# A macaron layer on eight cores: the scale factors in one piece, centring in halves, two jobs moved to GpSimd, and new orders

## The chip, the cores and the metric

The kernel runs on the 8 cores of one Trainium2 chip. Each core computes 512 of the 4,096 tokens and writes only those. The metric is device time in microseconds (us) of the slowest core, the median of several executions. There is no traffic between the cores.

## The reference, cut to what matters

```python
x = x + 0.5 * ffn(layernorm(x))       # ffn: D 128 -> 512 -> 512 -> 128, weights +1 or -1 from booleans k0, k1, k2
x = x + attn(layernorm(x))            # one head, width 128
x = x + 0.5 * ffn(layernorm(x))

def ffn(x):
    h = concatenate([x, -x]); h = relu(s0 * (h @ sign(k0))) * 2
    h = relu(s1 * (h @ sign(k1))) * 2
    return s2 * (h @ sign(k2))
def attn(x):
    q, k, v = x @ Wq.T + bq, x @ Wk.T + bk, x @ Wv.T + bv
    qk = q @ k.T
    theta = 0.5 + 0.2 * sigmoid(qk) + 0.15 * tanh(qk) + 0.1 * relu(qk)
    return softmax(theta) @ v @ Wo.T + bo
```

x is (4, 1024, 128). s0, s1 and s2 are scalars that arrive as an input.

## The kernel before, in words

A core has one half of one batch entry as its queries (chunk 0, 512 tokens) and needs the other half (chunk 1) too, for keys and values. So it runs the first FFN on 1,024 tokens and the last one on 512. The work is cut into groups of 256 tokens (a pair of tiles of 128): groups 0 to 3 are the first FFN, 4 and 5 the last one, on the tokens of 0 and 1 again.

A group goes through `transpose_pair` (x turned into columns), `layer_0` (two calls `(g, p)`, four products of 256 columns each), `layer_1` (written as single steps `(i, t)` of two products each), `layer_2` (a step is two products) and `transpose_ffn`. Between layers ScalarE takes the ReLU as a rounded high part (`h1_high`, `h2_high`, L419) and VectorE the rest as a low part (`h1_low`, `h2_low`, L660), and TensorE multiplies both with the weights. `x_high` (L414) and `x_low` (L654) do the same for x. VectorE adds the result to x (`residual`, L671), takes mean and variance (`statistics` L684, `aggregate` L689), GpSimd the power of -0.5 (`token_factor`, `reciprocal_std`), and VectorE writes the normalised x (`normalise`, L694), which `transpose_keys` (L1045) turns for keys, values and queries.

The attention has eight blocks `(h, j)`: half h of the keys and query tile j. For each there are `scores` (L1054), `relu_max` (L709), two tanh on ScalarE (`tanh_half` L447, `tanh_full` L451), `shift_add` (L714), `add_full` (L719), `transpose_theta` (L1068), `exps` (L455) and `attend` (L1073, four products). The two halves of a query tile are joined by `rescale`, `denominator`, `join_halves`, `reciprocal_sum` and `attention_out`.

The weights are prepared on the chip. k0 is multiplied with a centring matrix (`centred_weights`, L984) and brought out as `w0` with the sign of s0 (`first_weights`, L402, ScalarE, in one piece). `w1` comes from k1 in four pieces t, with the sign of s1: pieces 3 and 2 on GpSimd (L360), 1 and 0 on VectorE (L628). The signs themselves are five small VectorE operations (L619 to L625) on `s_col`, the three scalars repeated on all 128 partitions by the load (L399). The absolute values are multiplied into the token factors.

Every engine's program is one straight list, with waits on semaphores written in by hand. The lists at the top (`LAYER_0`, `SCORES` and so on) hold the order of each kind of operation, and `nth` turns a place in such a list into the value waited for. PSUM's eight banks are given out by the `*_BANK` tables. TensorE begins with 40 products of zeros (`keep_warm(40, 7)`, L1079), then the first `transpose_pair`. Loads go through two queues, SyncE's (SP) and ScalarE's (ACT), in this order:

```python
SP:  x[0:2]  x[2:4]  k1[0:2]  k1[2:4]  x[4:8]  w  b  k2  bo
ACT: k0  s (as s_col, repeated on 128 partitions)
```

Of the kernel before, what the change touches and what calls it, by code (L numbers as in the profile page):

```python
# [10 lines left out]
FP8 = mybir.dt.float8e4  # L11
# [22 lines left out]
X_HIGH = [0, 1, 2, 3, 5, 4]
H1_HIGH = [(0, 1), (0, 0), (1, 0), (1, 1), (3, 1), (2, 0), (3, 0), (2, 1), (5, 1), (5, 0), (4, 1), (4, 0)]
H2_HIGH = [(0, 1), (0, 0), (1, 1), (1, 0), (3, 1), (3, 0), (2, 0), (2, 1), (5, 0), (4, 1), (4, 0), (5, 1)]
FFN_OUT = [0, 1, 3, 2, 4]
KEY_FULL = [1, 0, 3, 2]
KEY_HIGH = [1, 0, 3, 2]
QUERY_HIGH = [1, 0]  # L40
TANH_HALF = [(0, 2), (0, 3), (0, 0), (0, 1), (1, 3), (1, 2), (1, 1), (1, 0)]
TANH_FULL = [(0, 2), (0, 0), (0, 3), (0, 1), (1, 3), (1, 2), (1, 1), (1, 0)]
VALUE_OUT = [0, 1, 3, 2]
EXPS = [(0, 2), (0, 3), (0, 1), (1, 2), (0, 0), (1, 3), (1, 1), (1, 0)]
SAVES = [2, 1, 3, 0]
RESCALES = [3, 2, 1, 0]
STATISTICS = [(0, 0), (3, 0), (1, 0), (2, 0), (0, 1), (1, 1), (3, 1), (2, 1), (5, 2), (4, 2)]
AGGREGATES = [(0, 0), (3, 0), (1, 0), (2, 0), (1, 1), (0, 1), (3, 1), (2, 1), (5, 2), (4, 2)]
X_LOW = [0, 1, 3, 2, 5, 4]
MIDDLE_DVE = [1, 0]  # L50
H1_LOW = [(0, 1), (0, 0), (1, 0), (1, 1), (3, 1), (2, 0), (3, 0), (2, 1), (5, 1), (5, 0), (4, 1), (4, 0)]
H2_LOW = [(0, 1), (0, 0), (1, 1), (1, 0), (3, 1), (3, 0), (2, 0), (2, 1), (5, 0), (4, 1), (4, 0), (5, 1)]
RESIDUALS = [0, 1, 3, 2, 4]
NORMALISED = [1, 0, 3, 2]
KEY_LOW = [1, 0, 3, 2]
QUERY_LOW = [1, 0]
RELU_MAX = [(0, 2), (0, 0), (0, 3), (0, 1), (1, 3), (1, 2), (1, 1), (1, 0)]
SHIFT_ADD = [(0, 2), (0, 3), (0, 1), (1, 3), (1, 2), (0, 0), (1, 1), (1, 0)]
THETA = [(0, 2), (0, 3), (0, 1), (1, 2), (0, 0), (1, 3), (1, 1), (1, 0)]
MAXIMUM_STEPS = [3, 1, 2, 0]  # L60
DENOMINATORS = [2, 3, 1, 0]
JOINS = [2, 3, 1, 0]
RECIPROCALS = [2, 3, 1, 0]
X2 = [2, 3, 0, 1]
RESIDUAL_TILES = [(5, 1), (5, 0)]
MIDDLE_POOL = [3, 2]
TOKEN_FACTORS = [0, 3, 1, 2, 5, 4]
RECIPROCAL_STDS = [1, 0, 3, 2]
# [15 lines left out]
ATT_BANK = ((0, 1, 7, 0), (6, 3, 5, 1))
# [7 lines left out]
def macaron_kernel(nc, x, w, b, bo, k0, k1, k2, s, out):  # L92
# [10 lines left out]
    BYTE = 2.0 ** 9  # L103
# [8 lines left out]
    with ExitStack() as ctx:  # L112
        def sb(name, shape, dt=F32):
            return ctx.enter_context(nc.sbuf_tensor(name, shape, dt))
# [9 lines left out]
        b_col = sb("b_col", [P, 3, 1])  # L124
        s_col = sb("s_col", [P, 3])
# [88 lines left out]
        normalised = sem("normalised")  # L214
# [24 lines left out]
        x2_done = sem("x2_done")  # L239
        z2_ps = sem("z2_ps")  # L240
# [4 lines left out]
        middle_dve = sem("middle_dve")  # L245
# [62 lines left out]
        def _(pool):  # L308
            def constants():
                nc.gpsimd.memset(centre[:, 0, :], -1.0 / D).then_inc(const_step, 1)  # L310
                nc.gpsimd.memset(centre[:, 1, :], 1.0 / D).then_inc(const_step, 1)
                pool.wait_ge(const_step, 2)
                nc.gpsimd.affine_select(out=centre[:, 0, :], in_=centre[:, 0, :], compare_op=ALU.not_equal,
                                        fill=1.0 - 1.0 / D, base=0, pattern=[[-1, P]], channel_multiplier=1)
                nc.gpsimd.affine_select(out=centre[:, 1, :], in_=centre[:, 1, :], compare_op=ALU.not_equal,
                                        fill=1.0 / D - 1.0, base=0, pattern=[[-1, P]],
# [12 lines left out]
            def magnitudes():  # L329
                nc.gpsimd.tensor_tensor(mag[:, 0:2], s_col[:, 0:2], sign[:], ALU.mult).then_inc(mag_step, 1)  # L330
# [995 lines left out]
```

## Time and profile before

| | us |
|---|---|
| median of 3 runs | 74.77 (74.55 to 76.47) |
| profiled execution, its own time | 74.76 |
| span of its slowest core (core 3) | 73.0 |
| spans of all cores | 71.9 to 73.0 |
| TensorE busy on core 3 | 65.7 (90%) |
| VectorE, ScalarE, GpSimd busy | 53.6, 37.8, 15.4 |

The span goes from the first to the last instruction of a core. The profiled execution's time is 1.8 us above it, and practically the median. Times inside the span are counted from its start.

### The profile page before, as it was taken

The page shows a single profiled execution, that of the slowest core. Times are in us where ns is not written, and L with a number is a line of the kernel's source. Part 1 is how long each engine was busy: PE and PEld are TensorE (multiplying, and loading weights), DVE is VectorE, ACT ScalarE, POOL GpSimd, SP SyncE. Part 2 cuts the span into 40 slices and gives each one's busy share as a digit, 9 for nine tenths or more (in the row PEclk, how much of TensorE's full clock was granted, in tenths as well). Part 3 has the DMA queues.
Part 4 walks back from the last instruction along what each step waited for, and adds up shares of the span by engine and source line. Part 5 has one row for each costly group of instructions (what it writes and reads, how often), then busy time and mean ns, then how long its engine had stood idle before and what let it go on. Part 6 is the DMA issues. An engine that isn't in the chain of part 4 may idle for free.

```text
span 73.0 us, 1412 instructions; the slowest of 8 cores (71.9 to 73.0 us)
## 1 busy us (share of the span) xinstructions
PE 65.7 (90%) x529; PEld 61.4 (84%) x529; DVE 53.6 (74%) x163; ACT 37.8 (52%) x85; POOL 15.4 (21%) x45
## 2 busy tenths in 40 slices
PE   4994399999999999999997789999999989999960
PEld 4992399999999999998764579899998689999950
DVE  0033749999962197999999999999999997406460
ACT  0601567157613223896249999888865524333500
POOL 5300597057051004400440000000000000840000
PEclk9999999999999999999999999999999999999999
DMA  0706900000000000000000000000000000000003
GB/s 2 206 8 224 279 2 9 0 0 0 0 0 0 0 13 0 0 0 0 0 0 4 0 0 0 9 0 0 0 0 0 0 0 0 9 0 0 0 9 135
DMA packets 2390, 1.66 MB, mean 23 GB/s; under 512 B 464, under 2 KB 2256, under 8 KB 2384
## 3 DMA queue, kind: packets, MB, share of 16 engines
q1 hardware_dynamic: 1968, 1.44, 6.5%
q10 hardware_dynamic: 416, 0.13, 0.7%
q8 instruction: 4, 0.07, 0.3%
q14 instruction: 2, 0.02, 0.1%
HBM read 1.31 MB, written 0.26 MB: 22 GB/s over the span
## 4 chain that ended last, share of the span: by engine, by line
PE 66%; DVE 18%; DMA 8%; issue 2%; ACT 2%; ACTq 1%
PE bank L1010 31%; PE bank L1073 9%; DMA s_col<-s_dram 8%; PE bank L1001 8%; PE bank L1020 7%; DVE terms L709 5%; PE bank L1068 4%; DVE terms L714 3%; DVE terms L719 2%; PE bank L1040 2%; DVE x_sb L671 2%; PE bank L1054 1%; DVE xn L694 1%; PE bank L1030 1%; DVE h L660 1%
## 5 line engine op out<-in xcount | busy, mean ns | idle before, releaser
L1010 PE MATMUL bank<-h,w 128*128 128x256 f32 x192 | 25.1, 281 | 0.4 <-DVE h L660 0.4
L1010 PEld LDWEIGHTS bank<-h,w 128*128 128x128 f32 x192 | 23.5, 188 | 0.6 <-DVE h L660 0.6
L660 DVE SCALAR_TENSOR_TENSOR h<-bank,h 128x512 fp32r<-128x512 f32 x24 | 16.2, 686 | 8.4 <-ACT h L419 8.2
L419 ACT ACTIVATE h<-bank 128x512 fp32r<-128x512 f32 x24 | 13.7, 598 | 16.8 <-PE bank L1010 11.4
L1001 PE MATMUL bank<-xn_t,w 128*128 128x256 f32 x48 | 7.3, 286 | 2.1 <-ACT w L402 2.1
L1001 PEld LDWEIGHTS bank<-xn_t,w 128*128 128x128 f32 x48 | 6.2, 188 | 2.6 <-ACT w L402 2.3
L1073 PE MATMUL bank<-value,p_t 128*128 128x130 f32 x64 | 8.3, 277 | 0.0
L1073 PEld LDWEIGHTS bank<-value,p_t 128*128 128x128 f32 x64 | 7.8, 191 | 0.1
L341 POOL TENSOR_TENSOR token_scale<-mean_var,eps_mhalf 128x2 f32<-128x2 f32 x6 | 1.2, 196 | 30.3 <-DVE mean_var L689 30.1
L1054 PE MATMUL bank<-key_t,query_t 128*128 128x512 f32 x24 | 7.4, 422 | 0.1
L1020 PE MATMUL bank<-h,w 128*128 128x256 f32 x40 | 6.8, 288 | 0.0
L684 DVE BATCH_NORM_STATS2 stats<-x_sb 128x6 f32<-128x128 f32 x20 | 4.7, 280 | 2.7 <-DMA x_sb<-x_dram 2.6
L1079 PE MATMUL bank<-zeros 128*128 128x128 bf16 x54 | 5.3, 280 | 1.0 <-DVE zeros L616 1.0
L447 ACT ACTIVATE tanh_h<-bank 128x512 f32<-128x512 f32 x8 | 4.9, 633 | 1.8 <-DVE terms L709 1.8
L714 DVE SCALAR_TENSOR_TENSOR terms<-terms,row_max,tanh_h 128x512 f32<-128x512 f32 x8 | 5.8, 742 | 0.0
L1079 PEld LDWEIGHTS bank<-zeros 128*128 128x128 bf16 x54 | 4.9, 133 | 1.0 <-DVE zeros L616 1.0
L1020 PEld LDWEIGHTS bank<-h,w 128*128 128x128 f32 x40 | 5.4, 188 | 0.0
L1068 PE MATMUL bank<-ident,terms 128*128 128x128 f32 x32 | 4.6, 278 | 0.8 <-DVE terms L719 0.7
L455 ACT ACTIVATE p_t<-bank 128x512 f32<-128x512 f32 x8 | 4.6, 603 | 1.4 <-PE bank L1068 1.3
L719 DVE SCALAR_TENSOR_TENSOR terms<-tanh_f,terms 128x512 f32<-128x512 f32 x8 | 5.3, 680 | 0.0
L1068 PEld LDWEIGHTS bank<-ident,terms 128*128 128x128 f32 x32 | 3.6, 141 | 1.7 <-DVE terms L719 1.6
L451 ACT ACTIVATE tanh_f<-bank 128x512 f32<-128x512 f32 x8 | 4.9, 629 | 0.2 <-DVE terms L709 0.2
(83 smaller groups left out, 84.1 us busy)
## 6 DMA issues: line engine op xcount, KB each, us to landing
x_sb<-x_dram SPq DMA_DIRECT2D x2, 128.0 KB, 3.1
k_u<-k_dram SPq DMA_DIRECT2D x2, 128.0 KB, 5.8
x_sb<-x_dram SPq DMA_DIRECT2D x1, 256.0 KB, 6.0
w_raw<-w_dram SPq DMA_DIRECT2D x1, 256.0 KB, 6.3
out_dram<-x_sb SPq DMA_DIRECT2D x2, 128.0 KB, 1.7
k_u<-k_dram ACTq DMA_DIRECT2D x1, 128.0 KB, 3.1
k_u<-k_dram SPq DMA_DIRECT2D x1, 64.0 KB, 5.7
bo_wide<-bo_dram SPq DMA_DIRECT2D x1, 64.0 KB, 4.8
```

The source lines that it names most:

```text
L419: nc.scalar.activation(out_ap, z, ACT.Relu).then_inc(done, 1)
L447: nc.scalar.activation(tanh_h[:, place(h, j) % 4, :], score_ps(h, j), ACT.Tanh, scale=0.5).then_inc(tanh_half_done, 1)
L660: nc.vector.scalar_tensor_tensor(out_ap, z, 0.0, high.bitcast(F32), ALU.max, ALU.subtract).then_inc(done, 1)
L714: nc.vector.scalar_tensor_tensor(terms[:, h, j, :], terms[:, h, j, :], row_max[:, h, j:j + 1], tanh_h[:, place(h, j) % 4, :], ALU.subtract ...
L719: nc.vector.scalar_tensor_tensor(terms[:, h, j, :], tanh_f[:, place(h, j) % 4, :], K_TANH / (K_SIGMOID / 2), terms[:, h, j, :], ALU.mult, ...
L1001: last = nc.tensor.matmul(bank[Z1_BANK[g][p]][:, i * PAIR:(i + 1) * PAIR], w0[:, 2 * p + i, :], xn_t[:, slot(g), part, :], start=(part == ...
L1010: last = nc.tensor.matmul(z, w1[:, t, i, :], h1[:, slot(g), part, t, :], start=(part == HI and bool(at & START)), stop=(part == LO and boo ...
L1020: last = nc.tensor.matmul(bank[Y_BANK[g]][:, 0:PAIR], w2[:, t, :], h2[:, slot(g), part, t, :], start=(part == HI and bool(at & START)), st ...
L1054: last = nc.tensor.matmul(out_ap, lhs(a), rhs(c), start=(n == 0), stop=(n == 2))
L1068: last = nc.tensor.transpose(theta_ps(h, j)[:, cols], terms[:, h, j, cols], ident[:])
L1073: last = nc.tensor.matmul(att_ps(h, j), p_t[:, place(h, j) % 4, t * P:(t + 1) * P], value[:, h * NJ + t, :], start=(t == 0), stop=(t == NJ ...
L1079: nc.tensor.matmul(bank[b_][:, 0:P], zeros[:], zeros[:], start=True, stop=True)
```

## The change

- `s` is loaded as one row of three numbers on one partition (`s_row`), second in SP's queue. A product with a row of ones (`spread_s`) puts it on all partitions of a PSUM bank. One VectorE operation (`half_signs`) makes +0.5 or -0.5 of it; another (`keep_s`) copies it out.
- `centred_weights` is done in two halves of 256 columns, permuted as they are read. Half 1 is brought out by VectorE, half 0 by ScalarE. The centring matrix carries the factor.
- k1's first piece moves to ACT's queue, behind k0. All four pieces of `w1` are made on GpSimd, in the order 1, 2, 3, 0.
- `normalise` moves from VectorE to GpSimd, behind `reciprocal_std`.
- The warming products are 17, 2, 2 and 2 where they were 40, 6 and 8. GpSimd makes the identity first, and the centring constants after it.
- VectorE takes the statistics of group 0 later.
- All engines get new orders, and the banks are given out anew. The attention runs its query tiles 0 and 1 first in both halves, and then 3 and 2; the last FFN begins with group 4 and not 5. Parts of group 4's layers 0 and 1 now stand between the last two `attend`s and after them.

```diff
             sp.dma_start(x_sb[:, 0:2, :], x_d[0][:, 0:2, :]).then_inc(x_in[0], 16)
+            sp.dma_start(s_row[:], s.rearrange("(a i) -> a i", a=1)).then_inc(s_in, 16)
             sp.dma_start(x_sb[:, 2:4, :], x_d[0][:, 2:4, :]).then_inc(x_in[1], 16)
-            sp.dma_start(k1_u8[:, 0:2, :], k1_d[:, 0:2, :]).then_inc(k1_in[0], 16)
...
             act.dma_start(k0_u8[:], k0.rearrange("(a p) f -> p a f", p=P)).then_inc(k0_in, 16)
-            act.dma_start(s_col[:], s.rearrange("(a i) -> a i", a=1).to_broadcast([P, 3])).then_inc(s_in, 16)
+            act.dma_start(k1_u8[:, 0:2, :], k1_d[:, 0:2, :]).then_inc(k1_in[0], 16)
...
+            def half_signs():
+                nc.vector.tensor_scalar(half_sign[:], bank[S_BANK][:, 0:2], 0.0, 0.5, ALU.is_ge,
+                                        ALU.subtract).then_inc(half_signs_done, 1)
+            def keep_s():
+                nc.vector.tensor_copy(s_col[:], bank[S_BANK][:, 0:3]).then_inc(s_kept, 1)
+            def first_weights(i):
+                nc.vector.tensor_scalar(w0[:, 2 * i:2 * i + 2, :], w0_ps_ap(i), half_sign[:, 0:1], None,
+                                        ALU.mult).then_inc(first_weights_dve, 1)
+            def spread_s():
+                nc.tensor.matmul(bank[S_BANK][:, 0:3], ones_row[:], s_row[:], start=True, stop=True).then_inc(s_ps, 1)
...
+            def normalise(g):
+                for j in TILES[g]:
+                    last = nc.gpsimd.tensor_scalar(xn[:, j, :], x_sb[:, j, :], mean_var[:, 1, j, 0:1],
+                                                   rstd[:, 1, j:j + 1], ALU.subtract, ALU.mult)
+                last.then_inc(normalised_pool, 1)
...
             pe.wait_ge(zeros_done, 1)
-            keep_warm(40, 7)
+            keep_warm(17, 7)
             pe.wait_ge(x_in[0], 16)
             pe.wait_ge(ident_done, 1)
             transpose_pair(0)
-            keep_warm(6, 7)
+            pe.wait_ge(s_in, 16)
+            pe.wait_ge(ones_row_done, 1)
+            spread_s()
             pe.wait_ge(k0_in, 16)
-            centred_weights()
+            pe.wait_ge(centre_done, 1)
+            centred_weights(1)
+            keep_warm(2, 7)
+            pe.wait_ge(s_kept, 1)
+            centred_weights(0)
+            keep_warm(2, 7)
             pe.wait_ge(x_in[1], 16)
             transpose_pair(1)
-            pe.wait_ge(first_weights_done, 1)
+            pe.wait_ge(first_weights_dve, nth(FIRST_DVE, 1))
             layer_0(0, 1)
-            keep_warm(8, 7)
+            pe.wait_ge(first_weights_act, nth(FIRST_ACT, 0))
             layer_0(0, 0)
+            keep_warm(2, 7)
...
+            pe.wait_ge(h1_low_done, nth(H1_LOW, 0, 1))
+            pe.wait_ge(middle_pool, nth(MIDDLE_POOL, 2))
+            layer_1(0, [(1, 2, START)])
             pe.wait_ge(x_in[2], 16)
             transpose_pair(2)
             transpose_pair(3)
...
             x_high(4)                                      # ScalarE, late in its list
...
+            layer_0(4, 1)                                  # TensorE, after attend(1, 3)
+            layer_0(4, 0)
+            pe.wait_ge(x2_done, nth(X2, 3))
+            transpose_tile(5, 1)
+            pe.wait_ge(exps_done, nth(EXPS, 1, 2))
+            attend(1, 2)
+            pe.wait_ge(h1_low_done, nth(H1_LOW, 4, 1))
+            layer_1(4, [(3, 2, START), (0, 2, START), (3, 3)])
+            pe.wait_ge(h1_low_done, nth(H1_LOW, 4, 0))
+            layer_1(4, [(3, 0), (0, 1), (0, 0)])
+            pe.wait_ge(x2_done, nth(X2, 2))
+            transpose_tile(5, 0)
```

VectorE's list in the attention, before and after, with (h, j) as above (r `relu_max`, s `shift_add`, f `add_full`, n `normalise`, k `key_low`, J the joining of a tile):

```
before: n3 r02 r00 n2 s02 r03 f02 k3 k2 r01 s03 r13 f03 r12 s01 s13 f01 s12 s00 r11 f12 f00 f13 s11 r10 f11 s10 f10 J2 J3 J1 x_low(5) J0
after:  r00 r01 s00 r02 r03 k3 f00 s02 k2 f02 s01 r11 f01 r10 s11 s03 s10 f11 f10 r13 f03 s13 r12 f13 J1 J0 s12 f12 x_low(4) J3
```

## Rows read from the trace of the kernel before

**Rows 1.** The page's busy times of core 3, by engine.
```profile
PE 65.7 (90%) x529; PEld 61.4 (84%) x529; DVE 53.6 (74%) x163; ACT 37.8 (52%) x85; POOL 15.4 (21%) x45
```

**Rows 2.** Spans and granted clock of the cores.
```profile
core 3: 73.0 us, clock 1.000
...
core 6: 71.9 us, clock 1.000
```

**Rows 3.** Chain of waits of core 3: start, length, what ran.
```profile
1.22 5.88 DMA s_col<-s_dram
...
7.71 0.70 ACT w L402
...
9.19 0.46 PE bank L1079 x8
9.65 1.47 PE bank L1001 x12
...
38.05 0.52 DVE xn L694 x2
...
60.38 6.37 PE bank L1010 x54
...
69.61 0.61 DVE x_sb L671 x2
```

**Rows 4.** Timeline of TensorE at the start, core 6: start, length, what.
```profile
0.98 3.97 PE L1079 MATMUL bank<-zeros 128*128 128x128 bf16 x40 [0.98 <-DVE zeros L616]
...
10.14 1.54 PE L1010 MATMUL bank<-h,w 128*128 128x256 f32 x11
```

**Rows 5.** Timeline of TensorE at the start, core 1.
```profile
5.22 0.64 PE L973 MATMUL bank<-ident,x_sb 128*128 128x128 f32 x2
...
10.96 0.71 PE L1010 MATMUL bank<-h,w 128*128 128x256 f32 x4
```

**Rows 6.** Timeline of TensorE at the start, core 3.
```profile
4.98 0.39 PE L973 MATMUL bank<-ident,x_sb 128*128 128x128 f32 x2
...
10.96 0.60 PE L973 MATMUL bank<-ident,x_sb 128*128 128x128 f32 x4
11.31 0.37 PE L1010 MATMUL bank<-h,w 128*128 128x256 f32 x1
```

**Rows 7.** Timeline of the other engines at the start, core 3.
```profile
3.54 0.49 DVE L684 BATCH_NORM_STATS2 stats<-x_sb 128x6 f32<-128x128 f32 x2 [2.62 <-DMA x_sb<-x_dram]
...
7.79 0.55 DVE L628 TENSOR_SCALAR w<-k_u,sign_2n 128x512 fp32r<-128x512 uint8 x1
...
8.86 1.51 POOL L360 TENSOR_SCALAR w<-k_u,sign_2n 128x512 fp32r<-128x512 uint8 x2
```

**Rows 8.** Loads of core 3: queue, size, median us from issue to landing.
```profile
k_u<-k_dram SPq DMA_DIRECT2D x2, 128.0 KB, 5.8
x_sb<-x_dram SPq DMA_DIRECT2D x1, 256.0 KB, 6.0
...
k_u<-k_dram ACTq DMA_DIRECT2D x1, 128.0 KB, 3.1
...
b_col<-b_dram SPq DMA_DIRECT2D x1, 1.5 KB, 6.0
```

**Rows 9.** Busy time in two stretches, core 3: TensorE, weight loads, VectorE, ScalarE, GpSimd.
```profile
38.00:40.00 2.00, 1.64 (x9) 0.88 (x7) 2.00 (x8) 1.96 (x8) 0.00 (x0) 1.00 0.01 4
40.00:42.00 2.00, 1.55 (x9) 1.13 (x9) 2.00 (x6) 2.00 (x6) 0.00 (x0) 1.00 0.00 0
```

**Rows 10.** Timeline of core 3 where the attention begins and ends.
```profile
33.56 0.60 PE L1054 MATMUL bank<-key_t,w_query 128*128 128x256 f32 x3
...
33.67 0.47 DVE L684 BATCH_NORM_STATS2 stats<-x_sb 128x6 f32<-128x128 f32 x2
...
58.69 0.42 DVE L654 TENSOR_TENSOR xn_t<-bank,xn_t 128x256 fp32r<-128x256 f32 x1
...
59.24 1.14 PE L1001 MATMUL bank<-xn_t,w 128*128 128x256 f32 x8
```

**Rows 11.** Groups of core 3 by line and shape: busy time, mean ns of one.
```profile
L660 DVE SCALAR_TENSOR_TENSOR h<-bank,h 128x512 fp32r<-128x512 f32 x24 | 16.2, 686 | 8.4 <-ACT h L419 8.2
...
L714 DVE SCALAR_TENSOR_TENSOR terms<-terms,row_max,tanh_h 128x512 f32<-128x512 f32 x8 | 5.8, 742 | 0.0
...
L694 DVE TENSOR_SCALAR xn<-x_sb,mean_var,rstd 128x128 f32<-128x128 f32 x8 | 2.3, 334 | 0.0
...
L356 POOL TENSOR_TENSOR rstd<-rstd,eps_mhalf 128x2 f32<-128x2 f32 x4 | 2.8, 695 | 0.3
```

More of the change, by code:

```diff
@@ L53 @@
[L53 to L66 removed]
+KEY_TRANSPOSES = [0, 1, 3, 2]
@@ new lines, in _ @@
+            add_full(0, 1)
+            dve.wait_ge(scores_ps, nth(SCORES, 1, 0))
+            relu_max(1, 0)
+            dve.wait_ge(tanh_half_done, nth(TANH_HALF, 1, 1))
+            shift_add(1, 1)
+            shift_add(0, 3)
+            dve.wait_ge(tanh_half_done, nth(TANH_HALF, 1, 0))
+            shift_add(1, 0)
+            dve.wait_ge(tanh_full_done, nth(TANH_FULL, 1, 1))
+            dve.wait_ge(shift_add_done, nth(SHIFT_ADD, 1, 1))
+            add_full(1, 1)
+            maximum_step(1)
@@ L902, in _ @@
[L902 to L910 removed]
+            maximum_step(3)
+            dve.wait_ge(x_high_done, nth(X_HIGH, 4))
+            x_low(4)
+            dve.wait_ge(rescaled, nth(RESCALES, 3))
@@ L949, in _ @@
             h1_low(4, 0)
+            dve.wait_ge(attends_ps, nth(ATTENDS, 1, 2))
+            dve.wait_ge(rescaled, nth(RESCALES, 2))
+            denominator(2)
+            join_halves(2)
+            dve.wait_ge(den_done, nth(DENOMINATORS, 2))
+            reciprocal_sum(2)
+            dve.wait_ge(rden_done, nth(RECIPROCALS, 2))
+            attention_out(2)
+            dve.wait_ge(x2_done, nth(X2, 2))
+            statistics(5, 2)
+            dve.wait_ge(x_high_done, nth(X_HIGH, 5))
+            x_low(5)
+            dve.wait_ge(statistics_done, nth(STATISTICS, 5, 2))
             aggregate(5, 2)
-            dve.wait_ge(statistics_done, nth(STATISTICS, 4, 2))
+            dve.wait_ge(h1_high_done, nth(H1_HIGH, 5, 0))
+            h1_low(5, 0)
             aggregate(4, 2)
-            dve.wait_ge(h2_high_done, nth(H2_HIGH, 5, 0))
-            h2_low(5, 0)
+            dve.wait_ge(h1_high_done, nth(H1_HIGH, 5, 1))
+            h1_low(5, 1)
             dve.wait_ge(h2_high_done, nth(H2_HIGH, 4, 1))
@@ L1196, in _ @@
+            values(3, 1)
+            pe.wait_ge(normalised_pool, nth(NORMALISED_POOL, 2))
             transpose_keys(2)
-            values(0, 1)
-            scores(0, 1)
+            pe.wait_ge(key_full_done, nth(KEY_FULL, 2))
+            values(2, 1)
+            values(3, 0)
+            pe.wait_ge(theta_done, nth(THETA, 0, 0))
+            transpose_theta(0, 0)
+            values(2, 0)
+            pe.wait_ge(key_low_done, nth(KEY_LOW, 2))
+            pe.wait_ge(tanh_half_done, nth(TANH_HALF, 0, 1))
@@ L1242, in _ @@
             attend(1, 1)
+            pe.wait_ge(theta_done, nth(THETA, 0, 3))
+            transpose_theta(0, 3)
+            pe.wait_ge(exps_done, nth(EXPS, 1, 0))
+            attend(1, 0)
+            pe.wait_ge(exps_done, nth(EXPS, 0, 3))
+            attend(0, 3)
+            pe.wait_ge(joined, nth(JOINS, 1))
+            transpose_theta(1, 3)
+            pe.wait_ge(x2_done, nth(X2, 1))
+            transpose_tile(4, 1)
+            pe.wait_ge(x2_done, nth(X2, 0))
+            transpose_tile(4, 0)
@@ new lines, in _ @@
+            pe.wait_ge(exps_done, nth(EXPS, 1, 3))
+            attend(1, 3)
+            pe.wait_ge(theta_done, nth(THETA, 1, 2))
+            transpose_theta(1, 2)
+            pe.wait_ge(x_low_done, nth(X_LOW, 4))
+            pe.wait_ge(half_0_saved, nth(SAVES, 2))
+            layer_0(4, 1)
[5 more added lines that the diff above has]
+            pe.wait_ge(h1_low_done, nth(H1_LOW, 4, 1))
```

798 lines of the change are left out of this document (378 added, 420 removed).

## The prediction, made before the change was run

> **What bounds the kernel now.** I read the busy times first. TensorE is busy for 65.7 of 73.0 us and no other engine comes near it [rows 1]. So the question is where TensorE's stream starts, where it has holes, and what follows it.
>
> Then the cores side by side. Core 6 ends 1.1 us before core 3 [rows 2]. Its first layer-1 product starts at 10.14 us, that of core 3 at 11.31 [rows 4, 6], 1.17 earlier. Core 1 starts at 10.96 [rows 5]. The end follows the start nearly one for one, so a microsecond won ahead of layer 1 is a microsecond of time.
>
> Then the chain of waits, for what sets that start. On core 3 it waits for the load of s, which lands at 7.10 (1.22 + 5.88), then the signs and `first_weights` of 0.70, so that layer 0 begins near 8.5 [rows 3]. That is not the whole story. On core 6 the 40 warming products alone fill 0.98 to 4.95 [rows 4], and on core 1 the first transposes stand at 5.22 [rows 5]; core 3's x pair had landed by 3.54 but is transposed at 4.98 [rows 6, 7]. So the warming holds TensorE back 1.4 us from data that is there, and the load of s comes on top on the worst core.
>
> Last, the attention. From 38 to 42 us VectorE is busy 4.00 of 4 us, ScalarE 3.96, TensorE 3.19 [rows 9]. It is VectorE that TensorE waits for there, with ScalarE just as full. After the last `x_low` (58.69, 0.42 long) TensorE runs without a hole from 59.24 to the last residual at 69.61 [rows 3, 10], 10.4 us.
>
> **The front, step by step.** Unit costs: a 256-column product 0.12 at full clock (12 in 1.47, 54 in 6.37 [rows 3]); a warming product 0.058 late (8 in 0.46 [rows 3]) and 0.10 at the start (40 in 3.97 [rows 4]). The latter ratio is that of 2.4 to 1.2 GHz. Core 1 shows the same at 5.22: its two transposes take 0.64, those of core 3 at 4.98 take 0.39 [rows 5, 6]. Both cores had run the same 40 warming products. So core 1 got the high clock later, though kept just as busy.
>
> I walk through the new start. The 17 warming products end at 0.98 + 1.7 = 2.7. x lands at about 3.5 [rows 7]. k0 lands at about 0.7 + 3.1 = 3.8 [rows 8]. s comes as one piece, second on SP; the trace has no such load. Bounds: as x does (3.1 to 3.5), or as late as the other 12-byte loads, 5.9 after issue as s_col [rows 3] or 6.0 as b_col [rows 8]. I take 3.5 to 4, as x and k0, issued next to it, land in about 3 us. The sign operation is ready at about 4.2; five small operations become one and a copy, off the path by then. Each centring half costs two products of 256 columns; bringing a half out is 256 columns, priced at `x_low`'s 0.42 [rows 10] instead of 0.70. `first_weights(1)` stands behind `x_low(0)` on VectorE and ends near 5.3; layer 0 can begin there instead of 8.5.
>
> After it come 16 layer-0 products, 1.9 at the high clock. Layer 1 would be ready at 7.5. It then waits for w1: k1's second piece lands about 5.8 after an issue at 2.1, so at 7.9 on core 3 [rows 8], and GpSimd needs 0.755 for each piece (2 in 1.51 [rows 7]) against 0.55 on VectorE. The wait asks for two pieces: 7.9 + 0.76 = 8.7. Pieces 3 and 0 follow at 9.4 and 10.2, when TensorE has four more steps and the transposes of pairs 2 and 3 to do, 1.4 us; about nothing is lost. On GpSimd the queue behind the w1 pieces is `last_weights`, the magnitudes and the token factors; their first user is a residual after 20 us, so they cost nothing. Group 0's statistics, moved back on VectorE, have the same cover.
>
> Before, layer 1 started at 11.31, but with the transposes already done (from 10.96 [rows 6]), so the comparable point is 10.96. With a high clock the front gives 10.96 - 8.7 = 2.3.
>
> With the low clock it gives less, and I expect that on the slowest core. The 17 early products are followed by waits, and core 1 shows that the clock can be late even behind 40. At 1.2 GHz the walk is: transposes 3.5 to 4.0, the centring halves 0.43 each and four warming products 0.4 to 5.5, transposes of pair 1 to 6.0, 16 products of 0.23 for layer 0 to 9.7. Layer 1 at 9.7, not 8.7. If the clock rises near 10.3, the stretch between costs half of itself, 0.3. So the point is about 10.0, a gain of about 1.0. I take 1.1, since core 3's late load goes too; bounds 0 and 2.9 (w1 at the earliest core's pace, as landings differ by about half a microsecond).
>
> **The middle** (layer 1 to the first `queries` at 33.56 [rows 10]) has no hole and the same products, so it cannot gain. Key transposes now wait for GpSimd: `reciprocal_std`'s power 0.70 [rows 11] and two normalise operations, for which I have 0.334 on VectorE [rows 11] and, as the upper bound, the 0.755 of a piece four times as wide. I take 0.4 each. From the statistics to `transpose_keys(0)` that is about 1.7 with the first small add; 16 layer-1 steps and more stand between, over 3 us. Nothing lost; without that cover it would be 0.3 per group.
>
> **The attention.** Before, VectorE is full from group 3's statistics (33.67) to the last `x_low` (59.1) [rows 10]: 25.4 us. After, the same stretch ends with `x_low(5)`. Two pairs of `normalise` leave it (0.52 as a pair [rows 3]): -1.0. One more `h1_low` comes ahead of it, 0.67 as 0.69 long with a little overlap [rows 11], and one more pair of statistics, 0.47 [rows 10]: +1.1. So VectorE is no shorter: 25.5. What changes is what TensorE has left behind it. Before 10.4. After: 8 products of layer 0, 42 of layer 1, 8 of layer 2 at 0.118, six short ones and two transposes, 7.5 in all, as 22 of group 4's layer-1 products now fit between. That is -2.9 + 0.1 = -2.8, if VectorE stays full.
>
> It won't. ScalarE is as full as VectorE early on [rows 9], and the new order asks it for two tanh, two exps and two value copies in a row before `shift_add(1, 1)`. Following both lists by hand I find VectorE idle there for 0.7 and about 0.5 more in hand-offs; the waits for `joined` ahead of `transpose_theta(1, 3)` hold TensorE too, with `attend(1, 3)` queued behind them. I take -1.5. Bounds: -2.8, and +0.3 if the new waits cost 3 us.
>
> The tail (residuals, 128 KB out) is the same in kind.
>
> **A rule against the change.** The trace shows no GpSimd operation beside `shift_add` or `add_full`, which read two SBUF tiles. The pair `normalise(2)` will now run beside `shift_add(0, 0)`. If the two exclude each other, one waits for the other: up to 0.74 [rows 11] for GpSimd, with `transpose_keys(2)`, `scores(1, 1)` and everything of half 1 behind it, and up to 0.4 for VectorE, on the full engine. That takes about 0.8 of the gain, 73.0, a rival of its own (0.12). The Trainium skill, "SBUF — State Buffer", section "Who interferes with whom", says that a DVE instruction with two SBUF inputs contends with a GpSimd instruction that reads SBUF, and that the later one blocks fully. By that rule the time is the 73.0; no row here shows it either way.
>
> **The sum.** The profiled execution took 74.76, the median 74.77. 74.76 - 1.1 (front) + 0 (middle) - 1.5 (attention) = 72.2.
>
> **The rivals.**
> - *The clock rises in time everywhere.* Then w1 bounds the front: -2.3 and -1.5 give 71.0. For it: core 3 had the high clock by 4.98. Against: core 1 had not, and now less runs before.
> - *The attention gains nothing* (ScalarE as the bound, or TensorE held by the waits for `joined`). 74.76 - 1.1 = 73.7. For it: ScalarE's 3.96 of 4 us.
> - *The change doesn't do what it says:* s lands as late as before, at 7.1 (b_col's 6.0 is for packets as small). Layer 0 would start near 7.9 and layer 1 near 9.8, which is the front I have already; only the gain of the better rival is gone. If k1 is late as well by 1 us, the front gives nothing: 73.3.
> - *The clock stays low: slower.* One mechanism: with 23 fewer warming products ahead of the first wait, the clock of one core rises late, at a time that no row here fixes. Each microsecond at 1.2 GHz beyond 9.7 costs half a microsecond. It eats the 1.3 left of the front by 12.3 and the attention's gain by 15.3; past 18 the kernel is over 2% slower, say 76.3. Against it: from 6 us on TensorE has hardly a hole, and core 1 rose with that much.
>
> **How the numbers follow.** My forecast 72.2 (71.4 to 73.0) has 0.40, the early clock (70.0 to 71.4) 0.22, the exclusion (72.6 to 73.5) 0.12, an attention without gain (73.0 to 74.0) 0.11, nothing at either place (73.3 to 75) 0.10, the low clock 0.05. The range 70.4 to 74.1 leaves out about 2 in 10, the far ends of the early clock and of the last two. About 2% (1.5 us) is what a measurement of this kernel can tell from no change, so faster means below 73.3: 0.40 + 0.22 + 0.08 of the 0.12 + 0.02 of the 0.11 = 0.72. Slower gets 0.06, the rest is 0.22.
>
> **What would show it.** In the new profile: s landed by 4 us and the first layer-0 product at 5.3 to 6.2; layer-0 products of 0.23 rather than 0.12 on the slowest core; the first layer-1 product at 9 to 10, with the granted clock saying which of the two bounds it; normalise near 0.4 on GpSimd, or near 1 if it is excluded; from `x_low(5)` to the last residual 7.6 us; VectorE idle about 1.2 us in the attention. The prediction is wrong if layer 1 starts after 10.5, if the middle has holes, or if TensorE's waits for `joined` add up to more than 2 us.

## The result, and the profile after

The changed kernel is slower: 76.09 us median (75.51 to 76.31) beside 74.86 for the kernel before on the same chip, ratio 1.016 [1.012, 1.020]. Forecast was 72.2, range 70.4 to 74.1. The loss is clear of the noise, but its interval reaches up to the 2% that the prediction took as what can be told from no change, so by that measure it stays undecided between slower and equal. The profiled execution took 76.31, its slowest core 6. Each ratio here leaves out the executions in which a core or a die ran long beside the others of the same kernel; medians and ranges hold all of them.

First the spans of the cores and the clock granted to TensorE, as a share of full speed (in [rows 2] it stands at 1.000).
```profile
core 0: 74.2 us, clock 0.977
core 1: 72.4 us, clock 0.992
core 2: 72.5 us, clock 1.000
core 3: 72.1 us, clock 1.000
core 4: 74.2 us, clock 0.977
core 5: 72.8 us, clock 1.000
core 6: 74.5 us, clock 0.977
core 7: 72.1 us, clock 1.000
```
Three cores lost clock, and these three are 1.4 to 2.4 us longer than the rest. The page says when: busy tenths and granted clock of core 6, a digit per 1.86 us.
```profile
PE   4889974699999999999999779999998999999960
...
POOL 5309999800048603999299800000000001550000
PEclk9999999956999999999999999999999999999999
```
TensorE has a dip in slices 6 to 8 (9.3 to 14.9 us), and behind it, in slices 9 and 10, the clock is down. GpSimd is full in slices 4 to 7. The chain of waits of core 6 (start, length, what ran) names the work that took the place of the load of s [rows 3]:
```profile
1.23 4.27 DMA k_u<-k_dram
...
5.68 7.97 POOL w L367 x4
...
13.70 0.51 PE bank L1026 x2
```
The four w1 pieces take 8.0 us, 2.0 each. The first starts at 5.68, so the load of k1 that comes first in the chain is what sets their start. The groups of core 6, by line and shape (busy us, mean ns of one):
```profile
L367 POOL TENSOR_SCALAR w<-k_u,half_sign 128x512 fp32r<-128x512 uint8 x4 | 8.0, 2002 | 3.1 <-DMA k_u<-k_dram 3.1
L372 POOL TENSOR_SCALAR xn<-x_sb,mean_var,rstd 128x128 f32<-128x128 f32 x8 | 6.3, 798 | 0.4
...
L363 POOL TENSOR_TENSOR rstd<-rstd,eps_mhalf 128x2 f32<-128x2 f32 x4 | 2.8, 710 | 0.3
```
The piece of the kernel before has the same width and types and took 0.755 [rows 7]. It multiplies and then adds; the new one subtracts 0.5 and then multiplies. TensorE's timeline on core 6 shows what that does (the bracket is the idle time ahead, with its releaser):
```profile
6.25 1.84 PE L1017 MATMUL bank<-xn_t,w 128*128 128x256 f32 x8
7.94 0.28 PE L1095 MATMUL bank<-zeros 128*128 128x128 bf16 x2
8.04 1.16 PE L1017 MATMUL bank<-xn_t,w 128*128 128x256 f32 x8
...
9.84 0.48 PE L1026 MATMUL bank<-h,w 128*128 128x256 f32 x2 [0.64 <-POOL w L367]
...
11.72 0.50 PE L1026 MATMUL bank<-h,w 128*128 128x256 f32 x2 [0.27 <-POOL w L367]
13.70 0.51 PE L1026 MATMUL bank<-h,w 128*128 128x256 f32 x2 [1.48 <-POOL w L367]
14.04 1.48 PE L1017 MATMUL bank<-xn_t,w 128*128 128x256 f32 x8
```
And the windows, first of core 3, which kept its clock, then of core 6 (us, busy of TensorE and weight loads, VectorE, ScalarE, GpSimd, clock, DMA share, GB/s):
```profile
10.00:14.00 4.00, 2.53 (x22) 2.32 (x21) 2.56 (x6) 0.91 (x3) 3.81 (x5) 1.00 0.00 0
14.00:18.00 4.00, 4.00 (x38) 4.00 (x37) 2.57 (x8) 1.90 (x4) 0.26 (x1) 1.00 0.02 4
```
```profile
10.00:14.00 4.00, 2.25 (x16) 1.85 (x16) 1.98 (x6) 0.38 (x1) 4.00 (x3) 1.00 0.00 0
14.00:18.00 4.00, 4.00 (x23) 4.00 (x22) 2.13 (x7) 1.45 (x3) 0.84 (x4) 0.57 0.01 4
```
The first (x..) of a line counts TensorE's products. From 14 to 18 us both cores are busy throughout, one with 38 products, the other with 23 at a granted clock of 0.57.

It helps to cut the span at two events that each core's timeline shows: the first layer-1 product (L1 below) and the first product of `queries`. In us:

| | first L1 | L1 to queries | queries to end | span |
|---|---|---|---|---|
| before, core 3 | 11.31 | 22.25 | 39.4 | 73.0 |
| after, core 6 | 9.84 | 26.25 | 38.4 | 74.5 |
| after, core 3 | 9.63 | 24.1 | 38.35 | 72.1 |

Of core 6 after beside core 3 before, the slowest of each, front and attention both gained, 1.5 and 1.0. The middle lost 4.0: 1.75 of holes behind the first L1, 0.35 for the transposes of x pairs 2 and 3, which stood ahead of L1 before, and 1.9 that are left for the clock. Core 3, which kept it and had no hole of 0.27, has 2.15 less, which is that hole and 1.9 again.

### The profile page after: what moved, and what is told of

Read it like the earlier page. It is cut to its first block, busy times and chain, and to the rows that moved or that the text cites. A ratio compares the mean times of both kernels' runs of the same rounds, so it can differ in the third digit from the quotient of the medians.

```text
span 74.5 us, 1365 instructions; the slowest of 8 cores (72.1 to 74.5 us)
## 1 busy us (share of the span) xinstructions
PE 66.8 (90%) x502; PEld 62.3 (84%) x502; DVE 51.2 (69%) x152; ACT 37.8 (51%) x85; POOL 27.8 (37%) x55
## 4 chain that ended last, share of the span: by engine, by line
PE 67%; POOL 17%; DMA 6%; DVE 3%; ACT 1%; issue 1%; ACTq 1%; POOLq 0%
PE bank L1026 31%; POOL w L367 11%; PE bank L1089 10%; DMA k_u<-k_dram 6%; PE bank L1017 6%; PE bank L1036 5%; PE bank L1084 5%; POOL xn L372 4%; PE bank L1070 4%; PE bank L1046 2%; POOL rstd L363 2%; PE bank L1061 1%; PE bank L1056 1%; PE bank L1065 1%; DVE x_sb L693 1%
## 5 line engine op out<-in xcount | busy, mean ns | idle before, releaser
L1026 PE MATMUL bank<-h,w 128*128 128x256 f32 x192 | 27.4, 292 | 2.4 <-POOL w L367 2.4
L1026 PEld LDWEIGHTS bank<-h,w 128*128 128x128 f32 x192 | 25.0, 198 | 3.1 <-POOL w L367 2.1
L367 POOL TENSOR_SCALAR w<-k_u,half_sign 128x512 fp32r<-128x512 uint8 x4 | 8.0, 2002 | 3.1 <-DMA k_u<-k_dram 3.1
L1017 PE MATMUL bank<-xn_t,w 128*128 128x256 f32 x48 | 8.0, 314 | 0.0
L1017 PEld LDWEIGHTS bank<-xn_t,w 128*128 128x128 f32 x48 | 7.1, 218 | 0.0
L1036 PE MATMUL bank<-h,w 128*128 128x256 f32 x40 | 6.9, 287 | 0.0
L372 POOL TENSOR_SCALAR xn<-x_sb,mean_var,rstd 128x128 f32<-128x128 f32 x8 | 6.3, 798 | 0.4
L1036 PEld LDWEIGHTS bank<-h,w 128*128 128x128 f32 x40 | 5.6, 189 | 0.0
L1070 PEld LDWEIGHTS bank<-key_t,query_t 128*128 128x128 f32 x24 | 4.1, 190 | 0.6
```

Source lines behind the costliest of these rows:

```text
L372: last = nc.gpsimd.tensor_scalar(xn[:, j, :], x_sb[:, j, :], mean_var[:, 1, j, 0:1], rstd[:, 1, j:j + 1], ALU.subtract, ALU.mult)
L1017: last = nc.tensor.matmul(bank[Z1_BANK[g][p]][:, i * PAIR:(i + 1) * PAIR], w0[:, 2 * p + i, :], xn_t[:, slot(g), part, :], start=(part == ...
L1026: last = nc.tensor.matmul(z, w1[:, t, i, :], h1[:, slot(g), part, t, :], start=(part == HI and bool(at & START)), stop=(part == LO and boo ...
L1036: last = nc.tensor.matmul(bank[Y_BANK[g]][:, 0:PAIR], w2[:, t, :], h2[:, slot(g), part, t, :], start=(part == HI and bool(at & START)), st ...
L1070: last = nc.tensor.matmul(out_ap, lhs(a), rhs(c), start=(n == 0), stop=(n == 2))
```

## The experiments

Thirteen kernels. The theory is that the subtraction makes a GpSimd operation slow; w1 then comes late, the hole costs once by itself and once more by the clock. The rival is that four pieces in a row are too much for GpSimd whatever their form, or VectorE's neighbourhood slows them.

**forms.** The kernel before with 16 more GpSimd operations behind its last `reciprocal_std`: eight forms, twice, whose output nobody uses.
```
+ gpsimd.tensor_scalar(o[0], u8, a, c, mult, add)             # L377
+ gpsimd.tensor_scalar(o[1], u8, 0.5, a, subtract, mult)      # L378
+ gpsimd.tensor_scalar(o[2], u8, -0.5, a, add, mult)          # L379
+ gpsimd.tensor_scalar(o[3], u8, a, c, mult, subtract)        # L380
+ ... f32: L381 subtract, mult (128 wide)   L382 mult, add (128)
+          L383 subtract, mult (512 wide)   L384 mult alone (512)
```


> The kernel before, with 16 extra GpSimd operations in that engine's idle time behind the last reciprocal_std (eight forms, each twice; their output is used by nobody). The trace of after has w1 at 2.00 us a piece (0.5 subtracted, then multiplied) where before had 0.755 (multiplied, then added), same size. Theory A, the pair of operations sets the price: the subtract-multiply forms cost 2.0 at 512 elements and 0.8 at 128, the multiply-add forms 0.76 and about 0.4. Theory B, a constant as the first scalar sets it: only the two uint8 forms with 0.5 or -0.5 are slow, and the 128-element subtract-multiply with two pointers is near 0.4. Theory C, the neighbours on VectorE slow GpSimd down: all forms are alike here.

76.60 us in its one execution. GpSimd's timeline on core 7, the shorter run of the forms named below, and both of L381:
```profile
37.35 0.77 POOL L377 TENSOR_SCALAR try_r<-k_u,sign_2n 128x512 fp32r<-128x512 uint8 x1
38.10 2.06 POOL L378 TENSOR_SCALAR try_r<-k_u,sign_2n 128x512 fp32r<-128x512 uint8 x1
...
41.33 2.09 POOL L380 TENSOR_SCALAR try_r<-k_u,sign_2n 128x512 fp32r<-128x512 uint8 x1
43.41 1.25 POOL L381 TENSOR_SCALAR try_f<-w_raw,sign_2n 128x128 f32<-128x128 f32 x1
...
53.98 0.78 POOL L379 TENSOR_SCALAR try_r<-k_u,sign_2n 128x512 fp32r<-128x512 uint8 x1
...
57.31 0.80 POOL L381 TENSOR_SCALAR try_f<-w_raw,sign_2n 128x128 f32<-128x128 f32 x1
58.10 0.44 POOL L382 TENSOR_SCALAR try_f<-w_raw,sign_2n 128x128 f32<-128x128 f32 x1
```
On uint8 add and multiply cost 0.77 in either order, and either order with a subtraction 2.06 or more. At 128 columns of f32 it is 0.80 against 0.44. So it is the subtraction, not its place, the constant or the type, that makes the difference. How large it is depends on the rest: over 512 columns of f32 subtract and multiply (L383) took 2.07 and a multiply alone (L384) 1.56; multiply and add was not tried there. The other run of each form shows the neighbourhood: 1.25 for 0.80, beside VectorE's operations on two SBUF tiles, and VectorE's `shift_add` has a mean of 870 ns instead of 742 [rows 11]. Nothing waits for these operations, yet from `queries` to the end the cores take 41.2 to 41.4 us instead of 39.4. The Trainium skill, "SBUF — State Buffer", section "Who interferes with whom", says that such a pair excludes each other and that the later one blocks fully. The trace agrees that the two can hinder each other: GpSimd's longer runs exceed the shorter ones by 0.4 to 0.95, all but that of the multiply alone (1.57 and 1.56). It doesn't agree that the later one always blocks fully. This `shift_add` of core 7 ran inside the 2.06 of L378 above, and neither is longer than elsewhere:
```profile
38.82 0.74 DVE L734 SCALAR_TENSOR_TENSOR terms<-terms,row_max,tanh_h 128x512 f32<-128x512 f32 x1
```
What decides between the two cases stays open.

**w1_addmul.** One constant and one operation of the changed kernel.
```
- nc.gpsimd.tensor_scalar(w1[...], k1_u8[...],  0.5, half_sign[:, 1:2], subtract, mult)
+ nc.gpsimd.tensor_scalar(w1[...], k1_u8[...], -0.5, half_sign[:, 1:2], add,      mult)
```


> The changed kernel with -0.5 added instead of 0.5 subtracted in w1, one word, same values. If subtraction is what is slow on GpSimd, a piece takes 0.76 and layer 1 has no hole; time 72 to 73. If the multiply-add pair alone is fast, a piece stays at 2.0 and the time at 76.

73.18 us (72.72 to 74.44), ratio 0.975 [0.969, 0.981]. In the group of w1 on core 0:
```profile
L367 POOL TENSOR_SCALAR w<-k_u,half_sign 128x512 fp32r<-128x512 uint8 x4 | 2.7, 692 | 3.6 <-DMA k_u<-k_dram 3.6
```
One line turns 1.6% slower into 2.5% faster. GpSimd still has all four pieces, and in this trace TensorE nowhere waits for them. (The 74.44 is the profiled execution: core 1 waited 1.18 us for its second pair of x.)

**w1_muladd.** The same by the form of the kernel before, multiply then add, with one small VectorE operation for the shift.

> The changed kernel with w1 in the form it had before (multiply by a pointer, add a pointer), with one more small VectorE operation for the second factor. Theory: the four pieces cost 3.0 us instead of 8.0, TensorE's waits for w1 (2.4 us on the slowest core) go, and with them the stretch at the low clock behind them (one of 3.4 us on the slow cores, worth 1.7): 76.1 - 2.0 to 3.7 = 72.4 to 74.1. Rival, the hole is only moved to the next wait (x_low or h1_low): above 75.

73.15 us (73.07 to 73.78), ratio 0.979 [0.973, 0.986]; the granted clock is 0.989 or more on every core, and TensorE nowhere waits for w1.

**before_submul.** The other way: the kernel before with its two GpSimd pieces in the new form.
```
- ... sign_2n[:, 0:1], sign_2n[:, 1:2], mult, add)
+ ... 0.5, sign_2n[:, 0:1], subtract, mult)
```


> The kernel before with its two GpSimd pieces of w1 in the new form, same values. If the form sets the price, its two pieces take 4.0 instead of 1.5 us and end at 12.9, so layer 1, which waits for both, starts at 12.9 instead of 11.3: 76.4, or more if the clock falls. If the price comes from the surroundings in the changed kernel, 74.8.

76.66 us (76.54 to 76.84), ratio 1.024 [1.019, 1.028]; a piece takes 2.01 instead of 0.755. The first L1 stands at 12.06 to 13.10 over the cores instead of 10.14 to 11.31, and core 3's mean granted clock is 0.970. The old kernel is spoiled by the same form without any other part of the change.

**after_fill.** The changed kernel with its slow w1, and dummy products into a free PSUM bank ahead of the three waits.
```
+ keep_warm(4, 1);  wait w1 piece 2;  ...  + keep_warm(3, 1);  wait piece 3;  ...  + keep_warm(22, 1);  wait piece 0
```


> The changed kernel as it is, slow subtract form of w1 included, with dummy products into a free PSUM bank ahead of TensorE's three waits for w1: 4, 3 and 22, which cover about 0.4, 0.2 and 1.3 of the holes of 0.64, 0.27 and 1.48 us. w1 comes as late as before. Theory 'the hole costs twice' (its own 2.4 us, and then TensorE's clock, which fell back behind it on cores 0, 4 and 6 for 3.4 us): the granted clock stays high on all cores, the spans of cores 0, 4, 6 fall from 74.3 to the others' 72.1 to 72.8, and the time from 76.1 to about 74.5 (ratio 0.997). Rival 'the late w1 costs all by itself': the clock may stay up, and the time remains at 76 (1.016), the slowest core still at 74.

74.99 us (74.41 to 75.76), ratio 1.002 [0.999, 1.004]. Core 0 in its 14 to 18 us, which in the changed kernel is where the clock was low:
```profile
14.00:18.00 4.00, 4.00 (x37) 4.00 (x36) 2.76 (x9) 1.71 (x4) 0.09 (x1) 1.00 0.00 0
```
37 products instead of 23; no core is below 0.990, and the slowest ends at 73.2 instead of 74.5. That holds beyond one trace: in the four executions of the changed kernel nine of 32 core readings of the granted clock stand at 0.968 to 0.977; in the ten of after_fill none of 80 is under 0.99. Of the 2.9 us between the changed kernel and w1_addmul, 1.1 is the clock and 1.8 the late w1 itself. (On core 6 the clock costs 1.9; the time goes by the slowest core, and with the holes filled another one, at 73.2, is the slowest.)

**addmul_norm_add.** From w1_addmul; normalise on GpSimd loses its subtraction too.
```
+ nc.gpsimd.tensor_scalar(neg_mean[:, n], mean_var[:, 1, n, 0], -1.0, None, mult)
- nc.gpsimd.tensor_scalar(xn[...], x_sb[...], mean_var[:, 1, j, 0:1], rstd[...], subtract, mult)
+ nc.gpsimd.tensor_scalar(xn[...], x_sb[...], neg_mean[:, j:j + 1],   rstd[...], add,      mult)
```


> The changed kernel with both kinds of GpSimd work freed of subtraction: the w1 pieces as add, multiply (as in w1_addmul, 73.2 us, 0.975 of before) and normalise as add of a negated mean, multiply. The one small operation more per group (the negation) costs about 0.15. Theory 'the subtraction is the price': a normalise of 128 columns takes about 0.44 instead of 0.80, a pair 0.9 instead of 1.6; where normalise stands on the chain of waits in the attention's beginning, 0.5 to 0.7 are won: 72.5 to 72.7 us, ratio 0.968. Rival 'normalise has cover': the operation gets shorter, and the time stays at 73.2 (0.975).

72.63 us (72.34 to 72.67), ratio 0.973 [0.968, 0.978]. The operation takes 446 ns instead of 798, and from `queries` to the end every core takes 38.0 instead of 38.4. The 0.4 is plain in the trace; the two ratios can't tell it from nothing.

**Normalise back on VectorE**, three tries from w1_addmul that differ in where the groups' operations stand in VectorE's order.
```
                       group 0             group 1             group 3               group 2
addmul_norm_dve        h2_low(3, 1)        h2_low(3, 0)        value_weights         relu_max(0, 1)
addmul_norm_dve_later  h2_low(3, 0)        h2_low(2, 1)        statistics(2, 1)      relu_max(0, 2)
addmul_norm_dve_mix    h2_low(3, 1)        h2_low(3, 0)        statistics(2, 1)      relu_max(0, 2)
```


> The changed kernel with the w1 pieces as add, multiply, and normalise of all four groups back on VectorE, each behind the h1/h2 or value operation that follows its aggregate. It says what the move of normalise to GpSimd is worth by itself. By the prediction's sum a pair costs VectorE 0.52, two of them inside the full stretch: 73.2 + 1.0 = 74.2 (ratio 0.99). Rival 'the move buys nothing': GpSimd's 1.6 for a pair stood on the chain, VectorE's 0.67 does not, and the two engines stretch each other: 72.7 to 73.3 (0.97 to 0.98).

75.95 us (75.12 to 76.25), ratio 1.013 [1.003, 1.023], outside both expectations. Queries to the end takes 40.4, and 41.8 to 42.0 on the three cores whose clock fell. On VectorE's timeline of core 1:
```profile
34.10 0.60 DVE L702 TENSOR_SCALAR xn<-x_sb,mean_var,rstd 128x128 f32<-128x128 f32 x2 [0.93 <-POOL rstd L363]
...
38.11 0.60 DVE L702 TENSOR_SCALAR xn<-x_sb,mean_var,rstd 128x128 f32<-128x128 f32 x2 [0.40 <-POOL rstd L363]
```
VectorE, the full engine here, stands still for GpSimd's power of -0.5, with `query_low` or `shift_add` queued behind it.

> As addmul_norm_dve (normalise on VectorE, w1 as add, multiply), but each normalise stands one or two operations later in VectorE's order: group 0 behind h2_low(3, 0), 1 behind h2_low(2, 1), 3 behind statistics(2, 1), 2 behind relu_max(0, 2). There VectorE waited 0.5, 0.9 and 0.4 us for GpSimd's power, and TensorE had holes of 1.6 and 1.4 in the attention behind which the clock fell. Theory 'it was my placing': the waits go and the time is 73.2 to 74.2 (0.98 to 0.99), what the operations themselves cost VectorE. Rival 'in the new order VectorE can't take them back wherever they stand', because keys of groups 3 and 2 come later: holes of over 1 us at the same place, 75 and more.

76.07 us (75.54 to 76.40), ratio 1.016 [1.011, 1.021]. Now the end is short (38.7 to 38.9) and the middle long (24.4 to 25.0 instead of 22.8): `transpose_keys` of groups 0 and 1 waits for normalise, as TensorE's line on core 7 shows.
```profile
33.64 0.44 PE L1061 MATMUL bank<-ident,xn 128*128 128x128 f32 x2 [1.00 <-DVE xn L702]
```


> Normalise on VectorE (w1 as add, multiply) with the better place of the two earlier tries for each group: 0 and 1 early, behind h2_low(3, 1) and h2_low(3, 0), 3 and 2 late, behind statistics(2, 1) and relu_max(0, 2). In the first try the stretch from the first layer-1 product to the first queries was as short as with GpSimd (22.8 us) and the rest long (40.4); in the second it was the other way round (24.8 and 38.9). Theory 'each try lost at one end only': 22.8 + 38.8 ahead of a start near 9.8 give a span of 71.4 and a time of 73.5 to 73.9 (ratio 0.985), that is 0.5 over GpSimd's, near the 1.0 that the prediction's sum gives two pairs. Rival 'VectorE can't take them back in this order': the wait only moves to the next operation, and the time is over 75.

73.65 us (73.38 to 73.94), ratio 0.986 [0.983, 0.989]. Both ends short: 22.8 and 38.8. So normalise on VectorE costs 0.5 over GpSimd's slow form (w1_addmul) and 1.0 over its fast one (addmul_norm_add), the latter as the prediction's sum had it; the two worse choices of place cost 2.3 and 2.4 more. The order of the kernel before was not tried with them.

**addmul_warm27, addmul_warm40.** w1_addmul with 27 and with 40 warming products instead of 17.

> w1_addmul with 27 warming products ahead of the first wait instead of 17, so that they end near 3.7 us, when x has landed. Theory 'the 17 made the clock late': TensorE's clock rises earlier than the 6.9 to 10.6 us of the changed kernel, the 16 layer-0 products take about 2.5 instead of 4.1 on the slowest cores, and the time falls by about 1: 72.3 us (ratio 0.965). Rival 'the waits between the products set the clock, not the count ahead of them': the clock rises as before and the time is 73.2 to 73.4.

71.84 us (71.52 to 73.08), ratio 0.962 [0.956, 0.968].

> The same with 40 warming products as in the kernel before, which end at 4.95 us, 1.4 behind the landing of x. Theory 'the 17 made the clock late': the clock rises at 4.3 to 7.0 as before; layer 1 starts near 8.7 to 9.3 on all cores, 72.2 to 72.7 us (0.965). Rival: what the clock gives is taken by the 1.4 of the later transposes, 73.2 or a little above.

72.45 us (71.95 to 72.49), ratio 0.970 [0.965, 0.976]. TensorE at the start, first in w1_muladd (17 products) on core 0, then with 27 on core 0:
```profile
0.98 2.00 PE L1103 MATMUL bank<-zeros 128*128 128x128 bf16 x17 [0.98 <-DVE zeros L641]
3.43 0.69 PE L995 MATMUL bank<-ident,x_sb 128*128 128x128 f32 x2 [0.46 <-DMA x_sb<-x_dram]
...
6.16 2.06 PE L1025 MATMUL bank<-xn_t,w 128*128 128x256 f32 x8
```
```profile
0.98 3.06 PE L1095 MATMUL bank<-zeros 128*128 128x128 bf16 x27 [0.98 <-DVE zeros L638]
...
5.69 1.21 PE L1017 MATMUL bank<-xn_t,w 128*128 128x256 f32 x8
6.74 0.29 PE L1095 MATMUL bank<-zeros 128*128 128x128 bf16 x2
6.83 1.19 PE L1017 MATMUL bank<-xn_t,w 128*128 128x256 f32 x8
8.53 0.48 PE L1026 MATMUL bank<-h,w 128*128 128x256 f32 x2 [0.51 <-POOL w L367]
```
Eight layer-0 products take 2.06, the pace of 1.2 GHz, against 1.2, that of 2.4 GHz. The ten products more fill the wait for x (0.46 above). With 27 all 16 layer-0 products run at the fast pace on every core, and the first L1 moves from 8.5 to 10.06 over the cores to 7.7 to 9.05. With 40 the clock is up too, but layer 0 of that core starts at 7.19.

**best_27.** All that gained: w1 and normalise without subtraction, 27 warming products.

> What gained, together: w1 as add, multiply; normalise on GpSimd as add of the negated mean, multiply; 27 warming products. If the gains add, 71.84 - 0.55 = 71.3 us (ratio 0.955). If TensorE finds normalise covered once the front is earlier: 71.8 (0.962).

71.28 us (71.11 to 71.46), ratio 0.953 [0.950, 0.955]; the gains add. It beats both kernels, and is 1 us under the forecast for the change itself.

**best_27r.** It with one pair of TensorE steps exchanged.
```
+ wait first_weights_dve; layer_0(0, 1)
  wait x_in[1]; transpose_pair(1)
- wait first_weights_dve; layer_0(0, 1)
```


> best_27 with the transposes of x pair 1 behind layer 0's first half instead of ahead of it. In the 27-product run TensorE waited up to 1.3 us there for the second x pair, with layer 0 of group 0 queued behind, whose operands were ready. Theory 'that wait holds the front': layer 0 starts about 1 us earlier on cores where the pair is late, layer 1 by 0.3 to 0.5, 70.9 us (0.950). Rival 'w1's second piece sets layer 1's start': TensorE's wait for w1 grows by what is won, 71.3 (0.955).

71.90 us (71.69 to 71.97), ratio 0.961 [0.958, 0.963]: slower by 0.6, which neither expected. The second pair is transposed later, so its `x_low(1)` on VectorE is late for its own layer 0; TensorE waits 0.33 us for it on all eight cores, where best_27 has no such wait. Core 4:
```profile
6.13 0.96 PE L1020 MATMUL bank<-xn_t,w 128*128 128x256 f32 x4
6.92 0.38 PE L990 MATMUL bank<-ident,x_sb 128*128 128x128 f32 x2
...
8.24 1.21 PE L1020 MATMUL bank<-xn_t,w 128*128 128x256 f32 x8 [0.33 <-DVE xn_t L679]
```
From the first layer-0 product to the first L1 it is 2.9 to 3.15 us on every core, and 2.2 to 2.6 on all but one in best_27 (2.9 on core 1, with a wait for w1).

## Why the prediction was wrong

- **What bounds the kernel, the comparison of cores:** sound. In the changed kernel itself it doesn't show (core 7 below), as the holes and the clock differ from core to core; with them gone the end follows the first L1 again: w1_muladd's cores spread 8.5 to 10.06 and their spans 69.9 to 71.3, in the same order but for a tenth.
- **s, signs, centring, layer 0:** nearly held. On core 6 s had landed by 4.2, against 3.5 to 4, and layer 0 began at 6.25, or 5.84 to 6.68 over the cores, against "5.3 to 6.2".
- **The low clock ahead of L1:** held in part. On core 6 the first eight products run at 0.21 each (1.69 from their start at 6.25 to 7.94) and the next eight at the fast pace. 0.23 throughout, as expected for the slowest core, stands on cores 1 and 7. These two lines are core 7's:
```profile
6.68 2.06 PE L1017 MATMUL bank<-xn_t,w 128*128 128x256 f32 x8
...
8.74 2.05 PE L1017 MATMUL bank<-xn_t,w 128*128 128x256 f32 x8
```
  Core 7 starts L1 last (10.59) and yet is one of the two that end first (72.1), as its hole behind it is the shortest, 0.56. The first L1 of core 6, 9.84, was inside "9 to 10", but not for the reason given: it waited 0.64 there for w1's second piece, not for layer 0. That the number fits is luck.
- **w1 on GpSimd: the step that failed.** "GpSimd needs 0.755 for each piece". It took 2.00. The 0.755 was right for the row it came from, a multiply and an add; the diff changed the pair of operations as well as the engine, and I carried the price over by width and type alone. Four pieces ended at 13.6 instead of near 10.2, and "about nothing is lost" became 2.4 us of holes on core 6. Nor was this price bounded: the trace had no GpSimd subtraction, so it was an operation not shown, and 0.755 an analogue.
- **The middle, "no hole" and "cannot gain":** it had holes (1.75 of those 2.4 us), and that had been named as a mark of a wrong prediction. What followed the hole was in no rival: the clock, once high, came down behind it on three cores and took 1.1 us of the time. My low-clock rival was about warming at the start, and it gave 76.3 for another reason; this is not what happened.
- **Normalise "0.4 each", pair and power 1.7 under cover of 3 us:** 0.80 each, the upper bound of 0.755 exceeded, by the same subtraction; without it, 0.45. In the middle the cover held. In the attention it did not: groups 3 and 2 stood on the chain of waits; of the first the lines are
```profile
37.44 0.72 POOL rstd L363
38.25 1.59 POOL xn L372 x2
```
- **The attention -1.5:** measured -1.0 from `queries` to the end, and -1.4 with the fast normalise. Between the prediction's own marks, group 3's statistics and the residual behind the last two transposes, it is 35.9 us before (33.67 to 69.61) and 34.6 after (36.32 to 70.88), so -1.4. The total was near because two errors cancel. VectorE's stretch up to the last `x_low` took 26.4 (25.4 busy, 0.9 idle), where 25.5 and an idle of 1.2 made 26.7. The tail behind it was expected at 7.5 and took 8.05:
```profile
62.83 1.11 PE L1017 MATMUL bank<-xn_t,w 128*128 128x256 f32 x8
...
70.88 0.61 DVE L693 SCALAR_TENSOR_TENSOR x_sb<-bank,token_scale,x_sb 128x128 f32<-128x128 f32 x2
```
  Its 66 products are the ones counted. The 7.5 was added up low: 58 at the 0.12 of [rows 3] are 7.0 already, and in core 6's chain of waits the six short ones and two transposes take 0.9. TensorE's waits for `joined` did not appear.
- **The exclusion:** it did not bear here. Normalise took 792 to 807 ns in all its eight runs, those beside the attention as well; VectorE's operations on two SBUF tiles mostly ran at other times: `shift_add(0, 0)` stood at 40.18 to 40.93 on core 6, the second pair at 40.89 to 42.46.

With w1's price as forecast the time is 73.2 (w1_addmul), inside the range and 1.0 above the forecast. On core 0 of w1_muladd the first L1 is at 10.06, the middle takes 22.8 and the rest 38.4; the forecast amounts to 9.9, 22.6 and 37.9. So half of the 1.0 is the attention, nearly all of it normalise's subtraction, and the rest is 0.2 at the front and 0.2 in the middle.

## What to carry to other kernels

A price holds for an engine, a width, a type and the pair of operations: when a diff changes `mult, add` to `subtract, mult`, look for a row with that pair, or bound it well above the nearest (here 2.7 times). A hole in TensorE's stream may be paid twice, once as idle time and again as a lower clock behind it, so dummy products ahead of an unavoidable wait are worth trying. An operation that needs another engine's late result belongs behind work of its own engine that covers the wait; a place one or two operations off cost more than the operation.

## What the runs showed of the hardware

- GpSimd's two-operation pass over 128x512 uint8 takes 0.69 to 0.77 us with add and multiply, and 2.00 to 2.09 with a subtraction at either place; over 128x128 f32 it takes 0.44 and 0.80. On VectorE a normalise with its subtraction takes 334 ns [rows 11], and in the same trace a multiply and add of that size (L641) takes 276, so there the form makes little difference.
- In the changed kernel TensorE's clock fell on exactly the cores that had three holes between 9 and 14 us (0.38 to 0.64, then 0.27, then 1.48: cores 0, 4 and 6). Cores 2 and 5, with two (0.16 or 0.26, then about 1.48), and 1, 3 and 7, with one, kept it. With the holes filled it stayed up on all eight, in ten executions. Which holes bring it down is a pattern of one trace, not a rule: addmul_norm_dve_later has holes of 0.75 and 1.00 on core 7, and there no core fell under 0.99.
- The granted-clock column says 1.00 at the start as well, though the products there run at the pace of 1.2 GHz, on core 7 of the changed kernel up to 10.6 us; the durations have to be read beside it.
- A GpSimd operation that nobody waits for can still cost time beside a full VectorE: the 16 of the first experiment made the stretch behind `queries` 1.9 us longer.
